# Delta rule phase: block inverses in four groups of four chunks inside the chunk loop, no triangle mask, matmuls grouped by their row count

### What does this kernel compute?

```python
def _delta_rule(q, k, v, beta):
    ...
    A = jnp.where(tril_strict, kb @ jnp.swapaxes(k, -1, -2), 0.0)
    inv = solve_triangular(eye + A, jnp.broadcast_to(eye, A.shape), lower=True)
    u = inv @ v
    w = inv @ kb
    ...
    def step(S, xs):
        q_i, k_i, u_i, w_i = xs
        attn = jnp.where(tril, q_i @ jnp.swapaxes(k_i, -1, -2), 0.0)
        u_adj = u_i - w_i @ S
        o_i = q_i @ S + attn @ u_adj
        S = S + jnp.swapaxes(k_i, -1, -2) @ u_adj
        return (S, o_i)
```

### What was edited?

- Block inverses: four groups of 4 chunks. The first is inverted before the loop, each later one during the first two chunks of the group ahead of it. A and Tb keep 8 chunks, and the key products of chunk t + 8 are computed in chunk t. The key loads have tiles of their own.
- The strictly lower mask is no longer applied to A; one VectorE instruction scales all 8 units by beta. Only blocks and elements below the diagonal are read afterwards.
- State and output: first the 128-row products of all units (before the wait for pm_ready), then all 64-row products, accumulated in PSUM. The state moved to banks 6 and 7.
- ScalarE copies the output of chunk t in chunk t + 1 and issues the first loads; the order of the DMA issues follows.

```diff
-    C, U, HC = S // P, B * H0, S // P // 2
-    Q4, BLK = 32, 32 * 32
+    C, U = S // P, B * H0
+    Q4, BLK, PER = 32, 32 * 32, 4
+    KEPT = 2 * PER
     V_STORES = 16 * B * (1 + P // 32)
-    ROUNDS = (0, 2, HC, HC + 2, C)
-    AHEAD_A, SUBST_SLOTS = 11, 5
...
-        ident, lower, upper = ph.sb("ident", [P, P]), ph.sb("lower", [P, P]), ph.sb("upper", [P, P])
+        ident, upper = ph.sb("ident", [P, P]), ph.sb("upper", [P, P])
         eye2 = ph.sb("eye2", [P, DK])
-        A = ph.sb("A", [P, C, U, P])
-        X, T = ([ph.sb(f"{s}{i}", [P, 2 * BLK]) for i in range(2)] for s in ("X", "T"))
-        outer = ph.sb("outer", [P, 2 * 16 * 16])
-        Tb = ph.sb("Tb", [P, C, U, 64])
+        A = ph.sb("A", [P, KEPT, U, P])
+        X, T = ([ph.sb(f"{s}{i}", [P, BLK]) for i in range(2)] for s in ("X", "T"))
+        outer = ph.sb("outer", [P, 16 * 16])
+        Tb = ph.sb("Tb", [P, KEPT, U, 64])
...
-        Xd, Td = ([nc.dram_tensor(f"{tag}_{s}{i}", [P * 2 * BLK], F32, kind="Internal").ap() for i in range(2)] for s in ("Xd", "Td"))
-        kf = [WU[:, 0:B * KT].rearrange("p (b k) n -> p b k n", b=B), WU[:, B * KT:U].rearrange("p (b k) n -> p b k n", b=B),
-              O[0][:].rearrange("p (b k a) d -> p b k (a d)", b=B, k=KT)]
...
+        Xd, Td = ([nc.dram_tensor(f"{tag}_{s}{i}", [P * BLK], F32, kind="Internal").ap() for i in range(C // PER)] for s in ("Xd", "Td"))
+        kf = [ph.sb(f"kf{i}", [P, B, KT, P]) for i in range(4)]
...
-        state = lambda lo, hi: ps[lo:hi, 4:6, 2 * (P + DK):BANK].rearrange("p a (s c) -> p a s c", s=2)
-        round_of = lambda c: max(r for r in range(4) if ROUNDS[r] <= c)
+        state = lambda u: ps[(u % 2) * DK:(u % 2 + 1) * DK, 6 + u % 2, (U // 2 + u // 2) * DK:(U // 2 + u // 2 + 1) * DK]
...
                 def diagonals_out(c):
-                    sp.wait_ge(sem["A_ready"], U * (c + 1))
+                    sp.wait_ge(sem["A_ready"], c + 1)
                     for g in range(4):
-                        at = ((c % HC) * U * 2 + g // 2) * 2 * BLK + (g % 2) * BLK
-                        dst = bass.AP(Xd[c // HC].tensor, at, [[Q4, Q4], [4 * BLK, U], [1, Q4]])
-                        sp.dma_start(dst, A[32 * g:32 * g + 32, c, :, 32 * g:32 * g + 32]).then_inc(x_out[c // HC], 16)
+                        dst = bass.AP(Xd[c // PER].tensor, ((c % PER) * U * 4 + g) * BLK, [[Q4, Q4], [4 * BLK, U], [1, Q4]])
+                        sp.dma_start(dst, A[32 * g:32 * g + 32, c % KEPT, :, 32 * g:32 * g + 32]).then_inc(x_out[c // PER], 16)
 
                 def diagonals_in(x):
-                    sp.wait_ge(x_out[x], 16 * 4 * HC)
-                    sp.dma_start(X[x][:], Xd[x].rearrange("(p c) -> p c", p=P)).then_inc(x_in[x], 16)
+                    sp.wait_ge(x_out[x], 16 * 4 * PER)
+                    if x >= 2:
+                        sp.wait_ge(sem["row_ready"], (x - 1) * (Q4 - 1))
+                    sp.dma_start(X[x % 2][:], Xd[x].rearrange("(p c) -> p c", p=P)).then_inc(x_in[x], 16)
 
                 def inverses(x):
                     sp.wait_ge(sem["row_ready"], (x + 1) * (Q4 - 1))
-                    sp.dma_start(Td[x].rearrange("(p c) -> p c", p=P), T[x][:]).then_inc(t_out[x], 16)
-                    sp.wait_ge(sem["cleared"], 3)
+                    sp.dma_start(Td[x].rearrange("(p c) -> p c", p=P), T[x % 2][:]).then_inc(t_out[x], 16)
+                    if not x:
+                        sp.wait_ge(sem["cleared"], 3)
+                    if x >= 2:
+                        sp.wait_ge(sem["x2_prod"], PER * (x - 1))
                     sp.wait_ge(t_out[x], 16)
-                    for r in (2 * x, 2 * x + 1):
-                        lo, hi = ROUNDS[r], ROUNDS[r + 1]
-                        for g in range(4):
-                            at = ((lo % HC) * U * 2 + g // 2) * 2 * BLK + (g % 2) * BLK
-                            src = bass.AP(Td[x].tensor, at, [[Q4, Q4], [4 * BLK, (hi - lo) * U], [1, Q4]])
-                            dst = Tb[32 * g:32 * g + 32, lo:hi, :, 32 * (g % 2):32 * (g % 2) + 32].rearrange("p c u j -> p (c u) j")
-                            sp.dma_start(dst, src).then_inc(tb_in[r], 16)
+                    for g in range(4):
...
+                        sp.dma_start(dst, src).then_inc(tb_in[x], 16)
+                    if x + 2 < C // PER:
+                        load_eye(x + 2)
 
...
-                for c in range(C):
-                    if c + 3 < C:
-                        sp.wait_ge(sem["kk_prod"], c + 1)
-                        load(kf[c % 3], kT_d, c + 3, k_first[c % 3])
-                    if c < 3:
-                        load_all(c)
-                    if c == HC:
-                        diagonals_in(0)
-                    if c == AHEAD_A:
-                        inverses(0)
+                for c in range(PER):
+                    load_key(c)
+                load_eye(0)
+                for c in range(PER):
+                    diagonals_out(c)
+                diagonals_in(0)
+                for c in range(PER, KEPT):
+                    load_key(c)
+                load_eye(1)
+                load_all(2)
+                inverses(0)
+                store_v(0)
+                store_v(1)
+                for c in range(PER, KEPT):
                     diagonals_out(c)
                 diagonals_in(1)
-                store_v(0)
-                store_v(1)
+                for c in range(KEPT, KEPT + 2):
+                    load_key(c)
                 for c in range(C):
-                    if c == 5:
-                        inverses(1)
+                    x, at = divmod(c, PER)
+                    if at == 0 and x and x + 1 < C // PER:
+                        diagonals_in(x + 1)
                     if c + 3 < C:
                         sp.wait_ge(sem["vtok_ready"], c + 1)
                         sp.wait_ge(sem["pm_ready"], c + 1)
                         load_all(c + 3)
+                    if c + KEPT < C:
+                        diagonals_out(c + KEPT)
+                    if c + KEPT + 2 < C:
+                        load_key(c + KEPT + 2)
+                    if at == 1 and x + 1 < C // PER:
+                        inverses(x + 1)
+                    if c + 2 < C:
+                        store_v(c + 2)
                     sp.wait_ge(sem["o_ready"], c + 1)
                     for b in range(B):
                         n = b * C + c
                         rows = O[c % 2][:, b * H0:(b + 1) * H0].rearrange("p u d -> p (u d)")
                         sp.dma_start(delta_out[n * P:(n + 1) * P, :], rows).then_inc(stored[c % 2], 16)
-                    if c + 2 < C:
-                        store_v(c + 2)
...
-                    pe.wait_ge(k_first[c % 3], 16 * B * (c // 3 + 1))
-                    if c >= 2:
-                        pe.wait_ge(sem["A_ready"], U * (c - 1))
-                    k = kf[c % 3]
+                    pe.wait_ge(k_first[c % 4], 16 * B * (c // 4 + 1))
+                    if c >= KEPT:
+                        pe.wait_ge(sem["pm_ready"], c - KEPT + 1)
+                    elif c >= 2:
+                        pe.wait_ge(sem["A_ready"], c - 1)
+                    k, bank = kf[c % 4], 4 if c >= KEPT else 6 * (c % 2)
                     for u, i, po in units:
...
                 def turns(c):
                     if c >= 2:
-                        pe.wait_ge(sem["S_ready"], c - 1)
+                        pe.wait_ge(sem["pm_ready"], c - 1)
+                        pe.wait_ge(sem["A_ready"], min(c - 2 + KEPT + 1, C))
...
-                pe.wait_ge(sem["consts"], 16 * 3)
-                for c in range(AHEAD_A):
+                for c in range(PER):
                     key_products(c)
                 pe.wait_ge(sem["more"], 16 * 3)
                 for c in range(2):
                     key_query(c)
                     turns(c)
-                for c in range(AHEAD_A, C):
+                for c in range(PER, KEPT):
                     key_products(c)
                 z1(0)
                 x1(0)
...
+                    if t:
+                        pe.wait_ge(sem["o_ready"], t)
+                    for u, i, po in units:
+                        pe.matmul(by_head(6, u, DK), ak[:, u, 0:P], wu[:, u, DK:], start=(i == 0 or not t), stop=not t)
+                    for u, i, po in units:
+                        mm = pe.matmul(state(u), ak[:, u, P:], wu[:, u, DK:], start=not t, stop=not t)
+                    if not t:
+                        mm.then_inc(sem["o_prod"], 1)
                     if not last:
                         z2(t + 1)
                     if t + 2 < C:
                         key_query(t + 2)
                     if not last:
                         x2(t + 1)
+                    if t + KEPT < C:
+                        key_products(t + KEPT)
                     pe.wait_ge(sem["pm_ready"], t + 1)
-                    for u, i, po in units:
-                        out = state(po, po + DK)[:, i // 2, i % 2]
```

(165 more changed lines are left out.)

14 lines of the change are left out of this document (3 added, 11 removed).

### What does the profiler show before the change?

One profiled execution on the slowest core, in us unless ns is written; L12 is line 12 of the kernel. 1 busy time (PEld: TensorE's weight loads), 2 busy tenths in 40 slices (PEclk: granted clock), 3 DMA queues, 4 the chain that ended last, 5 costly groups with the idle time before them and its releaser, 6 DMA issues. The chain is left out here.

```text
span 5563.4 us, 69977 instructions
## 1 busy us (share of the span) xinstructions
PE 3961.8 (71%) x22220; PEld 2320.7 (42%) x22220; DVE 2686.6 (48%) x3946; ACT 1849.5 (33%) x3142; POOL 1776.3 (32%) x2443
## 2 busy tenths in 40 slices
PE   3665997565538505599999999999999842038898
PEld 2235886532427403244444444444444322015454
DVE  3636210177310053566666666666667555951111
ACT  0301221111101102266666666666666600000111
POOL 0000000022020200266666666666666600000343
PEclk7856665576569858799999999999999965569999
DMA  4033224821144354776666676666666431020443
GB/s 131 30 120 87 73 60 97 253 71 46 47 162 151 109 177 154 240 230 213 212 215 212 209 220 212 214 216 207 210 215 216 150 95 61 0 72 31 112 112 79
DMA packets 550366, 795.76 MB, mean 143 GB/s; under 512 B 101857, under 2 KB 444542, under 8 KB 545675
## 3 DMA queue, kind: packets, MB, share of 16 engines
q1 hardware_dynamic: 507785, 715.51, 40.5%
q10 hardware_dynamic: 26914, 51.12, 3.5%
q0 software_dynamic: 15360, 25.00, 2.1%
HBM read 451.33 MB, written 339.53 MB: 142 GB/s over the span
## 5 line engine op out<-in xcount | busy, mean ns | idle before, releaser
L2083 ACT ACTIVATE att_PT<-att_ps 128x512 f32<-128x512 f32 x2048 | 1178.0, 596 | 682.8 <-PE att_ps L2026 641.4
L2026 PE MATMUL att_ps<-att_Q,att_K 105*128 105x512 bf16 (+7 forms) x2048 | 697.5, 348 | 138.5 <-ACT att_PT L2083 105.4
L2133 DVE TENSOR_REDUCE att_mh<-att_ps 128x1 f32<-128x768 f32 (+6 forms) x832 | 525.6, 657 | 385.0 <-PE att_ps L2005 377.4
L2005 PE MATMUL att_ps<-att_K,att_Q 111*128 111x512 bf16 (+7 forms) x2752 | 677.7, 329 | 0.2 <-DVE att_mh L2136 0.2
L2127 DVE TENSOR_REDUCE att_mh<-att_ps 128x1 f32<-128x1024 f32 x448 | 547.6, 1222 | 265.0 <-PE att_ps L2005 264.3
L2035 PE MATMUL att_ps<-att_PT,att_V 128*32 128x512 f32 x4096 | 557.8, 617 | 0.8 <-ACT att_PT L2083 0.8
L2227 POOL TENSOR_TENSOR att_stage<-att_stage,att_one 128x256 f32<-128x256 f32 x512 | 314.2, 614 | 570.4 <-ACT att_stage L2099 549.6
L2026 PEld LDWEIGHTS att_ps<-att_Q,att_K 105*128 105x128 bf16 (+1 forms) x2048 | 202.6, 99 | 637.5 <-ACT att_PT L2083 534.4
L2198 POOL TENSOR_TENSOR att_near<-att_near,att_nm 128x384 f32<-128x384 f32 (+1 forms) x512 | 398.7, 800 | 0.0
L514 PE MATMUL moe_ps<-moe_xT,moe_win 128*128 128x256 f32 (+1 forms) x1024 | 345.4, 496 | 44.3 <-ACT moe_xT L538 44.3
L2099 ACT COPY att_stage<-att_ps 128x512 f32<-128x512 f32 x512 | 297.8, 582 | 47.4 <-PE att_ps L1980 47.2
(11 more groups left out here) (333 smaller groups left out, 5879.4 us busy)
## 6 DMA issues: line engine op xcount, KB each, us to landing
att_band<-att_sheared SPq DMA_DIRECT2D x512, 384.0 KB, 4.2
att_sheared<-att_stage SPq DMA_DIRECT2D x475, 384.0 KB, 3.0
moe_win<-in_l_w SPq DMA_DIRECT2D x32, 1024.0 KB, 5.3
att_sheared<-att_stage SPq DMA_DIRECT2D x37, 512.0 KB, 3.5
moe_wout<-in_l_w SPq DMA_DIRECT2D x16, 1024.0 KB, 8.5
att_Q<-q ACTq DMA_DIRECT2D x186, 64.0 KB, 3.8
att_K<-k ACTq DMA_DIRECT2D x186, 64.0 KB, 3.7
fir_band<-in_fir_bands ACTq DMA_DIRECT2D x16, 576.0 KB, 8.6
```

The lines of the kernel that those rows point to most:

```text
L2005: mm = pe.matmul(bank[:, lo * P:hi * P], Q[b][0:rows, i * P:(i + 1) * P], K[b][0:rows, (j0 + lo) * P:(j0 + hi) * P], start=not adds, stop= ...
L2026: mm = pe.matmul(bank[:, lo * P:hi * P], K[p][0:rows, j * P:(j + 1) * P], Q[p][0:rows, (4 * q + lo) * P:(4 * q + hi) * P], start=True, sto ...
L2083: act.activation(PT[:, n % PTS, :], ps[:, 4 + n % 2, :], ACT.Exp, scale=SCALE).then_inc(sem["pt"], 1)
L2133: v.reduce_max(mh[:, i, at:at + 1], cols_of(x, y), AX.X)
```

### What were the times without the change?

| what | value |
|---|---|
| time, median of 3 | 5563.5 us (5563.13 to 5568.7) |
| time of the profiled execution, and its span | 5565.2 us, 5563.4 us |
| busy over the span | PE 71%, VectorE 48%, ScalarE 33%, GpSimd 32% |
| 598 to 652 us (two chunks of the loop) | PE busy 53.80 of 54.00, VectorE 10.33, ScalarE 11.55, granted clock 0.65, DMA share 0.39 |
| 652.2 to 657.8 us (part of one chunk) | PE busy 5.60 of 5.60, granted clock 1.00 |
| 661 to 671 us (output products of the same chunk) | PE busy 10.00 of 10.00, granted clock 0.50 |
| first DMA issue of the phase; VectorE's first instruction in it | 372.83 us; 381.07 us |
| VectorE's first instruction of the next phase | 911.77 us |

### What did the forecast say?

The prediction took TensorE to bound the loop. Loop 99, tail 8 and work ahead of the loop 38, minus 12 given back, made 133 us less: 5430 us, range 5385 to 5475.

### Faster or slower?

Change in run time: -2.8%.

The changed kernel takes 5404.0 us (median of 4, 5399.7 to 5413.8) against 5563.3 us: a ratio of 0.9716, 95% interval 0.9699 to 0.9733. The profiled execution has a span of 5412.0 us against 5563.4 us. The next phase starts at 744.41 us instead of 911.77 us, 167.4 us earlier. The whole gain lies in the delta rule phase; the code behind it is the same in both kernels and took 16 us more of the profiled span than before.

A forecast was written before the change was run, and what follows sets the result against it.

The forecast's parts named there:

- That TensorE bounds the loop and that alternating is dear: Chunk loop: TensorE busy 53.8 of 54 us; alternating 128-row and 64-row products seems to cost far more than the products.
- The grouped products: State and output products per chunk: 2.6 us (128-row) plus 2 to 2.5 us (64-row) at 2.4 GHz, 8 to 9 at 1.2.
- A chunk of 19.5 us, 99 us less over the loop: Chunk loop: a chunk falls from 26.1 to about 19.5 us, 6.6 us less, times 15 is 99 us.
- The key products: Added to TensorE's work inside the loop, in eight chunks: about 1.1 us.
- The work ahead of the loop, 38 us less: Before the first transition: substitution for four chunks begins earlier and is shorter, late second-group blocks give some back; 38 us less.
- a start 25 us earlier and 12 us less of substitution: Ahead of the loop: substitution begins about 25 us earlier and lasts an estimated 24 us instead of 36.1.
- The tail, 8 us less: Behind the last chunk's transition: about 8 us gained.
- Given back by the substitution inside the loop and by the hand-overs of a group: Loop: VectorE substitution in six chunks and waits for blocks at chunks 4 and 8 cost 12 us in all.
- 5 to 7 us of substitution ahead of a transition: Loop, six chunks: VectorE runs 5 to 7 us of substitution before the transition, part of the 12 us given back.
- The way to the other side: Loop: every group handover exposed for 20 us, SyncE's issue queue holds chunks to 26 us, clock stays 1.2 GHz; about 5575 us.

### Why the prediction came out right, and which terms were off

**Main cause.** The gain is the order of the state and output products. With that order alone changed, the kernel before took 5399.9 us, as much faster (ratio 0.9716) as with the whole change (5404.0 us); with the whole change but the old order it took 5562.4 us (one run), against 5561.6 us for the kernel before. All the rest of the change, the groups of four chunks, the dropped mask, the shorter work ahead of the loop, nets 10 us within the phase (744.4 against 754.3 us at its end with the new order, 901.7 against 911.8 with the old). In the total time that is not visible: the attention stage, whose code is the same, ran from 2098 to 2125 us in the profiled executions, longest in that of the changed kernel.

**Why the order matters.** In the old order each product had another row count than its neighbours. At 2.4 GHz a state product then started every 0.26 us; two products of equal row count side by side took the same 0.26 us, and eight and eight in a row took 1.2 us for 16 products instead of 4.1. At 1.2 GHz the 16 output products took 9.9 us alternating and 5.5 us grouped. Two things add up in this (the split is an estimate from these figures). First, a product that uses half of the array or less (64 output columns, or 64 rows) shares its time with an equal neighbour and not with one of another row count: in a row two state products take 0.15 us together, so 16 lone ones cost about 1.2 us of the 2.9. Second, each switch of row count has a price, some 0.11 us for the state products at 2.4 GHz (0.26 - 0.15), which makes the other 1.7 us. At 1.2 GHz a product that fills the array (128 rows, 128 columns) took 0.62 us when alternating and 0.45 us in a row, so 0.17 us for a switch. In an order of two and two, with 7 switches instead of 15, the state products took 2.1 us, and the output products at 1.2 GHz 6.7. The accumulation onto the result just written was the rival, and it is out: with it moved one product away, a product still started every 0.62 us at 1.2 GHz. The Trainium skill, page "TensorEngine Tiling (Array Packing)", section "Key Properties", says that changing the tiling mode drains TensorE while tiles of one mode load and multiply in parallel. The trace fits both: 0.17 us more at a switch where the array is full, and two half-array products in the time of one, 0.26 us. It does not show the drain itself.

**The clock.** In the old order the granted clock fell to 0.50 in the middle of these products (the mean of two chunks was 0.65); in the new order the late chunks ran at 1.00, and with 24 products added to each chunk so did all chunks but the first (0.96): 19.0 us at 1.00, TensorE busy for 18.57. So it was not the amount of matmul work as such that kept the clock low. Of the 13.2 us between a chunk of 26.85 us before and one of 13.68 us with the order alone changed, 2.9 (state, 2.4 GHz) plus 4.4 us (output, 1.2 GHz) are the order at equal clock; the other 6 us or so go with the clock. The new order does not keep the clock up by itself: three chunks of the kernel with only the order changed, and chunks of the changed kernel too, ran at 0.50 to 0.55 with TensorE busy nearly throughout (23.94 instead of 13.68 us for the former). With only the order changed the clock fell between 528 and 530 us, right behind a wait of TensorE of 2.12 us for the state, and stayed at 0.50 for some 80 us; in the changed kernel it fell between 656.0 and 657.6 us, within a wait of 3.02 us, and stayed there for some 23 us. The added products fill the first of these waits, so that run does not tell whether their work or the missing wait kept the clock up. In the old order the clock fell with no wait ahead of it. Why it fell there, and what ended the slow stretches, is open.

**Step by step.**
- That TensorE bounds the loop and that alternating is dear: right. The grouped products were put at 4.6 to 5.1 us at 2.4 GHz and 8 to 9 at 1.2; they took 4.2 and 7.6 with the order alone changed.
- A chunk of 19.5 us, 99 us less over the loop: too little. The 26.1 us of a chunk, less 15.2 for the products and with 1.1 for the key products, leave 7.5 us for the grouped products, near their size at 1.2 GHz, while most chunks ran at 2.4. With the order alone changed a chunk took 16.3 us on average, 147.2 us less over the loop. The key products were put at 1.1 us; the chunk at 1.00 with them took 15.2 us and one without them 13.5.
- The work ahead of the loop, 38 us less: 42.4 measured. Its terms, a start 25 us earlier and 12 us less of substitution, make 37 before anything is given back; measured were 28.1 and 12.8 us. The tail, 8 us less: 10.3 measured.
- Given back by the substitution inside the loop and by the hand-overs of a group (the chunks in which the next group's blocks travel), 12 us: too little. The loop of the changed kernel takes 276.9 us, that with the order alone changed 244.3 us, 32.6 us less. The two hand-over chunks take 29.9 and 27.4 us, where one with the same products takes 15.2: 26.8 us more, and in the first of them VectorE waited 14.1 us for the blocks. Three chunks with substitution take 22.4, 22.4 and 20.1 us, with VectorE busy for 20.1, 20.1 and 19.0 of them: the loop is bound there by VectorE, for which the prediction had 5 to 7 us of substitution ahead of a transition. (These are more than 32.6 us because the kernel with the order alone changed has its own three chunks of 23.9 us.) The prediction laid the wait to blocks that leave behind the output store of the chunk before. That is so in part: with their read issued earlier, 10.2 of the 14.1 us stayed; of these, 8.0 us are the way through DRAM, from the first write to the landing of the read (3.1 of them for the issue of the four writes), and 2.2 us other issues ahead of the writes. The way through DRAM was the larger part.
- So the two errors had opposite signs. The predicted loop gain of 99 - 12 = 87 us was 147.2 - 32.6 = 114.6 us, and the total of 133 us came to 159 us. That it lies inside the range owes something to luck: with the chunk as it was measured and the other terms as predicted, the sum would have been 181 us less, 5382 us, just below the range.
- The way to the other side, hand-overs exposed and a clock that stays low, did exist in part: with the old product order put back into the changed kernel, 34 of the 44 us won ahead of the loop were given back, and the hand-over chunks took 37.2 and 38.6 us.

### What carries over to other kernels?

Order the matmuls of a chunk by their number of contracted rows, so that equal ones are neighbours; a chain of accumulations can be split for this, since the distance between its members cost nothing that could be seen here. Where each product leaves half of the array free, even two equal neighbours bring more than half of it. Look at the start times of neighbouring products for it: a busy TensorE says nothing of this loss. And test each part of a compound change alone: here one reordering carried the gain, and a rebuilt pipeline won 42 us at the front of the phase and gave 33 of them back in its loop.

### What did the runs show of the hardware beyond that?

An f32 product that leaves half of the array free takes as long alone between products of another row count as two of them side by side: 0.26 us at 2.4 GHz with 64 output columns, 0.62 us at 1.2 GHz with 64 rows and 128 columns. Two products that fill the array took 1.04 us at 1.2 GHz where one took 0.62. The granted clock fell while the trace showed TensorE busy without a gap (10.00 of 10.00 us at 0.50 in the old order), and stayed at 1.00 under more products in the grouped order. The Trainium skill, page "TensorE: Matmul & The Clock Gate", section "What's actually happening", has activity release the throttle. The run with added products fits that; the slow chunks in grouped order, TensorE busy for 23.84 of 23.94 us in one of them, show that busy time in the trace is not enough to tell.
